# Graph attention on one core: three exact bfloat16 pieces and a selection matrix in place of eight float32 transposes

## The chip, the cores and the metric

The kernel runs on one core of one Trainium2 chip. The metric is the time of one execution on the device, in microseconds (us), as the median of several runs. A profiled execution gives one more time, with a trace of every instruction.

## The reference

The program is a small graph network: a graph convolution, a top-1 mixture of experts, a graph attention layer and a top-2 mixture of experts, each on the layer norm of x and added to x. There are 3125 nodes of 256 features and 50000 edges, sorted by destination. The change lies in the attention layer. Cut to what matters:

```python
e = x_l[src] + x_r[dst] + (ea @ W_e).reshape(-1, H, C)     # H = 4 heads, C = 64
e = jnp.where(e > 0, e, NEG_SLOPE * e)
logits = jnp.einsum('ehc,hc->eh', e, att)
m = jax.ops.segment_max(logits, dst, num_segments=N)
a = jnp.exp(logits - m[dst])
denom = jax.ops.segment_sum(a, dst, num_segments=N)
out = jax.ops.segment_sum(x_l[src] * (a / denom[dst])[..., None], dst, num_segments=N)
```

## The kernel before

The kernel is one program of several stages: it sorts the edges into tiles of 128 destination nodes, runs the convolution, the first experts, the preparation of the attention tables, the edge loop of the attention (`attend`), its finish, and the second experts. Only `attend` is touched.

`attend` works on blocks ("supers") of 256 edges that all go to one tile of 128 destinations: two halves of 128 edges (`SUB = 2`, index j), an edge on each of the 128 partitions (lanes). There are 227 blocks. The softmax is computed in one pass, with a running maximum per destination (`mrun`), and an accumulator (`acc`) that is rescaled when the maximum grows.

The blocks run as a software pipeline written out by hand: in step s every engine does work on the blocks s to s - 5, in a fixed order, straight-line code with no loop. TensorE does, in this order:

- block s - 2: the logits (L2350 to L2355), from the relu of z (`rz`), into the PSUM bank `bank_l`;
- block s - 5: the aggregation (L2362 to L2369), a product of the one-hot of destinations with the weighted values;
- block s - 1: z (L2377 to L2386), the sum of the source rows, the projected edge attributes and the destination rows, transposed so that features lie on the lanes;
- block s - 2: logits to all lanes (L2391 to L2395). For the maximum per destination, every lane (a destination) must see the logits of all 256 edges. Each head and half is a float32 transpose of one logit column that is read as 128 equal columns, so that the result has the same row on every lane: eight transposes into `ps_lb`;
- block s: transposes of the one-hot and of the edge attributes (L2400 to L2405);
- block s - 3: the maximum of each edge's destination, looked up by products with three bfloat16 pieces of the maximum (L2410 to L2414).

VectorE does in a step: the masked maximum of block s - 3 over `ps_lb` (L2430, four instructions), the exponent's argument of s - 4 (L2435), the logits `ls` of s - 2 out of PSUM with the source's part added (L2439), the one-hot of s (L2442), the new maximum of s - 3 (L2449), the weighted values `val` of s - 4 (L2452), the remainder and difference of the maximum of s - 3 (L2458, L2460), the accumulator of s - 5 (L2465), the last piece of the maximum `mlow` (L2468), and the stored maximum (L2472). ScalarE copies the one-hot and attributes out of PSUM (L2306 to L2308), rescales the accumulator (L2318), takes the exponentials (L2324, L2335), computes half of the weighted values (L2328), and the relu of z (L2340). GpSimd gathers source rows (L2290); SyncE loads edge records (L2275), ten blocks ahead.

Every handover is a semaphore (`S[...]`): the producer counts it up and the consumer's queue, which is in order, waits for a count. A few helpers appear in the code: `live(s, k, n)` says that block s - k exists, `uppers(v)` reads the upper 16 bits of each float32 as bfloat16, and `wait` skips a wait for zero.

Of the kernel before, what the change touches and what calls it, by code (L numbers as in the profile page):

```python
# [19 lines left out]
F32 = mybir.dt.float32  # L20
BF16 = mybir.dt.bfloat16
# [6 lines left out]
P = 128  # L28
# [2169 lines left out]
def attend(nc, K, A):  # L2198
# [8 lines left out]
    with ExitStack() as c:  # L2207
        def t(name, shape, dt):
            return K["sb"]("l_" + name, shape, dt, c)
# [7 lines left out]
        pen = t("pen", [P, U, SUPER], F32)  # L2217
        stk = t("stk", [STK, U, SUPER], BF16)
        rz = t("rz", [P, 2, 2, SUPER], F32)
        ls = t("ls", [P, U, SUB, HEADS], F32)  # L2220
        arg = t("arg", [P, U, SUB, HEADS], F32)
        junk = t("junk", [P, HEADS, SUPER], BF16)
        tmax, mnew, dm, cexp = (t(n, [P, U, HEADS], F32) for n in ("tmax", "mnew", "dm", "cexp"))
# [8 lines left out]
        ps_stk = bank_t[0:STK, P:2 * P].bitcast(BF16)  # L2232
        bank_l = c.enter_context(nc.psum_tensor("l_bank_l", [P, 512], F32))
        ps_lg = bank_l[:, 0:SUB * HEADS].rearrange("p (j h) -> p j h", j=SUB)
        ps_z = [c.enter_context(nc.psum_tensor(f"l_ps_z{k}", [P, 2, SUPER], F32)) for k in range(2)]
        ps_lb = c.enter_context(nc.psum_tensor("l_ps_lb", [P, HEADS, SUPER], F32))
        ps_ag = [c.enter_context(nc.psum_tensor(f"l_ps_ag{k}", [P, 512], F32)) for k in range(2)]
        ps_md = [ps[:, AGW + AUX:AGW + AUX + SUB * HEADS].rearrange("p (j h) -> p j h", j=SUB) for ps in ps_ag]
        s_ra = [sem(f"l_ra{k}") for k in range(U)]
        s_rows = K["dma_sems"]("l_rows", U)  # L2240
        names = ("hot stk_ps hot_c stk_c z rz lg ls lb tm mn mr ml dm mst c md arg a val1 val ag sc acc pb"
                 ).split()
        S = {n: sem("l_" + n) for n in names}
        LAST = 5
        WORDS = 40
# [24 lines left out]
        @block.sync  # L2270
        def _(sp):
            def load(s, u, i, _):
                wait(sp, S["ag"], s - U + 1)
                sp.nop(nofuse=True)
                sp.dma_start(ra[:, u, :, :], K["rec_a"][bass.ds(s * SUPER, SUPER), :]  # L2275
                             .rearrange("(j p) c -> p j c", p=P)).then_inc(s_ra[u], 16)
            run_straight(SUPERS, U, 0, load)
            K["clear_stale"](sp)
# [63 lines left out]

        @block.tensor
        def _(pe):
            def step(s, u, i, ctx):
                if live(s, 2, SUPERS):
                    r, v = s - 2, (u - 2) % U
                    pe.wait_ge(S["rz"], r + 1)
                    wait(pe, S["ls"], r)
                    for j in range(SUB):  # L2350
                        lg, cols = ps_lg[:, j, :], slice(j * P, (j + 1) * P)
                        for k in range(2):
                            pe.matmul(lg, rz[:, v % 2, k, cols], A["att_d"][:, k, :], start=(k == 0), stop=False)  # L2353
                        mm = pe.matmul(lg, stk[:, v, cols], A["wea_s"][:, :], start=False, stop=True)
                    mm.then_inc(S["lg"], 1)  # L2355
                if live(s, 5, SUPERS):
                    r, v = s - 5, (u - 5) % U
                    ag = ps_ag[v % 2]
                    pe.wait_ge(S["val"], r + 1)
                    pe.wait_ge(S["val1"], r + 1)  # L2360
                    wait(pe, S["acc"], r - 1)
                    for j in range(SUB):  # L2362
                        pe.matmul(ag[:, 0:AGW], hot[:, v, j, :], val[:, v % 2, j, :, :].rearrange("p h c -> p (h c)"),  # L2363
                                  start=(j == 0), stop=(j == SUB - 1))
                    for j in range(SUB):
                        mm = pe.matmul(ag[:, AGW:AGW + AUX], uppers(hot[:, v, j, :]),
                                       ra[:, v, j, A_AUX:REC_A].bitcast(BF16)[:, 0:AUX],
                                       start=(j == 0), stop=(j == SUB - 1))
                    mm.then_inc(S["ag"], 1)  # L2369
                if live(s, 1, SUPERS):  # L2370
                    r, v = s - 1, (u - 1) % U
                    b = early(pe, ctx[s - 1])
                    pe.wait_ge(S["hot_c"], 2 * r + 1)
                    pe.wait_ge(S["stk_c"], r + 1)
                    wait(pe, S["rz"], r - 1)
                    pe.wait_ge(s_rows[v], 16 * SUB * (i - (1 if u < 1 else 0)) + 16 * SUB)
                    for k in range(2):  # L2377
                        z, cols = ps_z[v % 2][:, k, :], slice(k * P, (k + 1) * P)
                        for j in range(SUB):
                            pe.matmul(z[:, j * P:(j + 1) * P], rows[:, v, j, cols], ident[:, :],  # L2380
                                      is_transpose=True, start=(j == 0), stop=False)
                        pe.matmul(z, A["we_s"][:, cols], stk[:, v, :], start=False, stop=False)
                        for piece in range(3):
                            mm = pe.matmul(z, A["xr_p"][:, bass.ds(b, 1), piece, cols].rearrange("p o d -> p (o d)"),  # L2384
                                           hot_b[:, v, :], start=False, stop=(piece == 2))
                    mm.then_inc(S["z"], 1)  # L2386
                if live(s, 2, SUPERS):
                    r, v = s - 2, (u - 2) % U
                    pe.wait_ge(S["ls"], r + 1)
                    wait(pe, S["tm"], 4 * r)  # L2390
                    for h in range(HEADS):  # L2391
                        for j in range(SUB):
                            mm = pe.transpose(ps_lb[:, h, j * P:(j + 1) * P],  # L2393
                                              ls[:, v, j, h:h + 1].to_broadcast([P, P]), ident[:, :])
                    mm.then_inc(S["lb"], 1)  # L2395
                if live(s, 0, SUPERS):
                    pe.wait_ge(S["hot"], s + 1)
                    wait(pe, S["hot_c"], 2 * s)
                    wait(pe, S["stk_c"], s)
                    for j in range(SUB):  # L2400
                        pe.transpose(ps_hot[:, j * P:(j + 1) * P], uppers(hot[:, u, j, :]), K["ident_b"][:, :])
                    for j in range(SUB):
                        mm = pe.transpose(ps_stk[:, j * P:(j + 1) * P], ra[:, u, j, A_STK:A_ONE].bitcast(BF16),
                                          K["ident_b"][:, :])
                    mm.then_inc(S["stk_ps"], 1)  # L2405
                if live(s, 3, SUPERS):
                    r, v = s - 3, (u - 3) % U
                    pe.wait_ge(S["ml"], r + 1)
                    wait(pe, S["acc"], r - 1)
                    for j in range(SUB):  # L2410
                        for n, part in enumerate((mlow[:, v, :], uppers(mrest[:, v, :]), uppers(mnew[:, v, :]))):
                            mm = pe.matmul(ps_md[v % 2][:, j, :], hot_b[:, v, j * P:(j + 1) * P], part,
                                           start=(n == 0), stop=(n == 2))
                    mm.then_inc(S["md"], 1)  # L2414
            run_straight(SUPERS, U, LAST, step, buckets(ENG.PE))

        @block.vector
        def _(dve):
            def step(s, u, i, ctx):


# [14 lines left out]
                if live(s, 2, SUPERS):  # L2436
                    r, v = s - 2, (u - 2) % U
                    dve.wait_ge(S["lg"], r + 1)
                    dve.tensor_tensor(ls[:, v, :, :], ps_lg, rows[:, v, :, D:ROW_L], ALU.add).then_inc(S["ls"], 1)  # L2439
                if live(s, 0, SUPERS):  # L2440
                    dve.wait_ge(s_ra[u], 16 * i + 16)
                    dve.tensor_tensor(hot[:, u, :, :],  # L2442
                                      K["iota_f"][:, :].rearrange("p (o n) -> p o n", o=1).to_broadcast([P, SUB, P]),
                                      ra[:, u, :, A_LOC:A_LOC + 1].to_broadcast([P, SUB, P]), ALU.is_equal
                                      ).then_inc(S["hot"], 1)
                if on3:
                    dve.wait_ge(S["tm"], 4 * r3 + 4)
                    wait(dve, S["mst"], r3)
                    dve.tensor_tensor(mnew[:, v3, :], tmax[:, v3, :], m, ALU.max).then_inc(S["mn"], 1)  # L2449
                if on4:  # L2450
                    dve.wait_ge(S["a"], r4 + 1)
                    dve.tensor_tensor(val[:, v4 % 2, 0:SUB - 1, :, 0:HC],  # L2452
                                      rows[:, v4, 0:SUB - 1, 0:D].rearrange("p j (h c) -> p j h c", h=HEADS),
                                      val[:, v4 % 2, 0:SUB - 1, :, HC:HC + 1].to_broadcast([P, SUB - 1, HEADS, HC]),
                                      ALU.mult).then_inc(S["val"], 1)
# [673 lines left out]
```

## Time and profile before

| what | value |
|---|---|
| median of 3 runs | 2783.24 us (2782.58 to 2786.66) |
| the profiled execution's own time | 2777.42 us |
| its span, first to last instruction | 2775.4 us |
| TensorE products busy | 2397.2 us (86%) |
| VectorE busy | 1882.4 us (68%) |
| ScalarE busy | 1411.9 us (51%) |
| GpSimd busy | 1270.7 us (46%) |

Times are in microseconds from the span's start unless they are marked ns. PE is TensorE's products, PEld its weight loads, which overlap them, DVE VectorE, ACT ScalarE, POOL GpSimd and SP SyncE. L2393 is line 2393 of the kernel before. The ends of matmuls are modelled and consecutive matmuls overlap, so the time that one takes up in the queue is read from start to start. The edge loop of `attend` runs from about 1286 to 2336 us.

### The profile page before, as it was taken

Reading aid. Unit: us, or ns where it says so; the run is one execution under the profiler, and the core shown is the slowest. Engines: PE = TensorE matmul, PEld = TensorE weight load, DVE = VectorE, ACT = ScalarE, POOL = GpSimd, SP = SyncE. Lnnn points to the kernel's source line nnn. Section 1 sums busy time; section 2 is a strip of 40 time slices with the busy share of each in tenths; the row PEclk is TensorE's granted clock in tenths of the full one; section 3 lists DMA queues with packets and bytes.
Section 4 is the critical chain, followed back from the end, with each engine's and each line's share of the span. In section 5 each row is a group of like instructions: output and inputs, shape, how many; then the busy total and the mean of one; then the engine's idle time right before and its main releaser. Section 6 shows DMA issues by size and latency. Waiting matters only on the chain. (4 is left out here: it accounts for less than half of the span.)

```text
span 2775.4 us, 59720 instructions
## 1 busy us (share of the span) xinstructions
PE 2397.2 (86%) x16268; PEld 1922.8 (69%) x16268; DVE 1882.4 (68%) x6985; ACT 1411.9 (51%) x4549; POOL 1270.7 (46%) x1299
## 2 busy tenths in 40 slices
PE   5985869998875998777999999999999999169994
PEld 3884537876642555445999999999999998146663
DVE  8785799999867234255666666666666676965445
ACT  1781004444421222245888888888888886611110
POOL 1236777777752775134444444444444440005441
PEclk9786679999986999888999999999999998569997
DMA  5303434443463346133222222322223244052224
GB/s 175 98 27 105 103 94 101 103 103 104 104 82 123 104 154 194 36 110 113 72 72 72 73 71 72 74 73 71 71 72 75 70 72 128 30 214 71 65 59 158
DMA packets 252542, 261.41 MB, mean 94 GB/s; under 512 B 143396, under 2 KB 202783, under 8 KB 251844
## 3 DMA queue, kind: packets, MB, share of 16 engines
q0 software_dynamic: 57344, 151.11, 20.6%
q1 hardware_dynamic: 191572, 103.26, 13.2%
q8 instruction: 146, 2.39, 0.4%
q10 hardware_dynamic: 3312, 3.28, 0.3%
q14 instruction: 168, 1.38, 0.2%
HBM read 198.46 MB, written 59.06 MB: 93 GB/s over the span
## 5 line engine op out<-in xcount | busy, mean ns | idle before, releaser
L2290 POOL DMA_INDIRECT l_rows<-xl_tab,l_ra x454 | 442.8, 975 | 572.5 <-DMA l_ra<-rec_a 481.3
L2431 DVE CUSTOM_DVE_ANT_0 l_junk<-l_ps_lb,l_pen 128x256 bf16<-128x256 f32 x908 | 331.4, 421 | 281.9 <-PE l_ps_lb L2393 281.7
L1011 POOL DMA_INDIRECT room_a<-h_tab,c_rec x432 | 440.4, 1019 | 138.9 <-issue 83.8
L1058 PE MATMUL c_ps<-room_a 128*128 128x256 f32 x864 | 312.2, 451 | 91.9 <-DVE room_a L1340 51.1
L1058 PEld LDWEIGHTS c_ps<-room_a 128*128 128x128 f32 x864 | 161.8, 211 | 192.4 <-DVE room_a L1340 126.7
L1028 ACT ACTIVATE s_cum<-iota_f,c_row_f 128x128 f32<-128x128 f32 x391 | 122.8, 389 | 314.2 <-PE c_ps_s L1096 207.8
L2363 PE MATMUL l_ps_ag<-l_val,l_hot 128*128 128x260 f32 x908 | 256.5, 405 | 0.1
L2328 ACT ACTIVATE l_val<-l_rows,l_val 128x64 f32<-128x64 f32 x908 | 241.7, 337 | 7.4
L2318 ACT ACTIVATE room_a<-room_a,l_cexp x908 | 241.3, 345 | 1.3 <-issue 1.3
L2353 PE MATMUL l_bank_l<-g_att_d,l_rz 128*128 128x4 f32 x1816 | 240.5, 253 | 0.4 <-ACT l_rz L2340 0.4
L2393 PE MATMUL l_ps_lb<-ident,l_ls 128*128 128x128 f32 x1816 | 235.3, 273 | 0.0
L1096 PE MATMUL c_ps_s<-s_cum 128*128 128x272 f32 x782 | 230.3, 392 | 0.0
L2353 PEld LDWEIGHTS l_bank_l<-g_att_d,l_rz 128*128 128x128 f32 x1816 | 225.6, 190 | 0.5 <-ACT l_rz L2340 0.5
L2384 PE MATMUL l_ps_z<-l_hot_b,g_xr_p 128*128 128x256 bf16 x1362 | 223.7, 272 | 0.0
L1347 DVE TENSOR_TENSOR x_sb<-x_sb,c_ps 128x256 f32 x432 | 179.3, 415 | 65.3 <-PE c_ps L1058 60.4
L2393 PEld LDWEIGHTS l_ps_lb<-ident,l_ls 128*128 128x128 f32 x1816 | 204.2, 137 | 2.8
L2380 PE MATMUL l_ps_z<-ident,l_rows 128*128 128x128 f32 x908 | 181.8, 282 | 4.5 <-DMA l_rows<-xl_tab,l_ra 4.5
L2340 ACT ACTIVATE l_rz<-l_ps_z 128x512 f32<-128x512 f32 x227 | 135.5, 597 | 67.1 <-PE l_ps_z L2384 67.1
L2363 PEld LDWEIGHTS l_ps_ag<-l_val,l_hot 128*128 128x128 f32 x908 | 154.9, 190 | 13.7 <-issue 0.2
L1096 PEld LDWEIGHTS c_ps_s<-s_cum 128*128 128x128 f32 x782 | 148.6, 190 | 22.2
L1340 DVE TENSOR_SCALAR room_a<-iota_f,c_rec 128x128 f32<-128x128 f32 x432 | 149.5, 346 | 11.6 <-DMA c_rec<-rec_c 9.9
L2815 ACT ACTIVATE e_room<-e_room 128x512 f32<-128x512 f32 x56 | 35.3, 630 | 236.0 <-DVE e_room L3079 236.0
(593 smaller groups left out, 5598.9 us busy)
## 6 DMA issues: line engine op xcount, KB each, us to landing
m_w<-in_L_ffn_w SPq DMA_DIRECT2D x16, 1024.0 KB, 7.9
rec_a<-room_a SPq DMA_DIRECT2D x114, 102.0 KB
l_ra<-rec_a SPq DMA_DIRECT2D x227, 51.0 KB, 2.1
e_w<-in_L_ffn_W SPq DMA_DIRECT2D x16, 512.0 KB, 12.6
l_rows<-xl_tab,l_ra POOLq DMA_INDIRECT x454
room_a<-h_tab,c_rec POOLq DMA_INDIRECT x432, 2.8
xrr_tab<-q_xrr SPq DMA_DIRECT2D x25, 256.0 KB, 2.0
f_xrr<-xrr_tab SPq DMA_DIRECT2D x5, 1280.0 KB, 13.3
```

The costliest lines, as they stand in the source:

```text
L1011: pool.indirect_dma_start(rows[:, u, :], None, K["h_tab"], bass.IndirectOffsetOnAxis(ap=rec[:, n % RSLOTS, k, 0:1].bitcast(I32), axis=0)). ...
L1058: pe.matmul(ps[s % NB][:, :], hot[:, u, :], rows[:, s % RU, :], start=True, stop=True).then_inc(s_agg, 1)
L1096: mm = pe.matmul(ps_s[g % 2][:, 0:SLOTS_A * WORDS_A], hot_r[:, k % HR, col - first, :], hot_f[:, k % HF, col - first, :, :].rearrange("p q ...
L2290: pool.indirect_dma_start(rows[:, u, j, :], None, K["xl_tab"], bass.IndirectOffsetOnAxis(ap=ra[:, u, j, A_SRC:A_SRC + 1].bitcast(I32), axi ...
L2318: ins = act.activation(head, head, ACT.Copy, scale=cexp[:, v, h:h + 1])
L2328: ins = act.activation(val[:, v % 2, last, h, 0:HC], rows[:, v, last, h * HC:(h + 1) * HC], ACT.Copy, scale=val[:, v % 2, last, h, HC:HC + 1])
L2353: pe.matmul(lg, rz[:, v % 2, k, cols], A["att_d"][:, k, :], start=(k == 0), stop=False)
L2363: pe.matmul(ag[:, 0:AGW], hot[:, v, j, :], val[:, v % 2, j, :, :].rearrange("p h c -> p (h c)"), start=(j == 0), stop=(j == SUB - 1))
L2380: pe.matmul(z[:, j * P:(j + 1) * P], rows[:, v, j, cols], ident[:, :], is_transpose=True, start=(j == 0), stop=False)
L2384: mm = pe.matmul(z, A["xr_p"][:, bass.ds(b, 1), piece, cols].rearrange("p o d -> p (o d)"), hot_b[:, v, :], start=False, stop=(piece == 2))
L2393: mm = pe.transpose(ps_lb[:, h, j * P:(j + 1) * P], ls[:, v, j, h:h + 1].to_broadcast([P, P]), ident[:, :])
L2431: dve.tensor_tensor_reduce(junk[:, h, :], ps_lb[:, h, :], pen[:, v3, :], 1.0, -3.0e38, ALU.add, ALU.max, tmax[:, v3, h:h + 1]).then_inc(S[ ...
```

## The change

The logits of a block, 128 lanes by 2 halves by 4 heads in float32, get two more float32 arrays beside them in the new tile `lsp`: the remainder after the logit's upper 16 bits, and the remainder of that after its upper 16 bits. The upper halves of the three add up to the logit. VectorE makes the two remainders right behind `ls` (tile `lsp`, index k), each with a wait for the one before. TensorE then transposes the 12 bfloat16 columns (3 pieces by 4 heads) of each half, two transposes, into 12 lanes of the bank `bank_l` (`ps_lt`); this stands behind the aggregation and ahead of z in its queue. VectorE copies the 12x256 result to `lt` (two buffers), behind the new maximum and ahead of `val` in its queue. Where the eight transposes stood, TensorE does four products of 256 columns, one for each head: a 12x128 matrix of zeros and ones (`pick`) selects the three pieces of the head, adds them and puts the sum on all 128 lanes of `ps_lb`. `pick` is built once, by three VectorE instructions at the head of its queue, and TensorE waits for it once.

```diff
-        ls = t("ls", [P, U, SUB, HEADS], F32)
+        NPC = 3
+        lsp = t("lsp", [P, U, SUB, NPC, HEADS], F32)
+        ls = lsp[:, :, :, 0, :]
+        lt = t("lt", [NPC * HEADS, 2, SUPER], BF16)
+        pick_f, pick = t("pick_f", [NPC * HEADS, HEADS], F32), t("pick", [NPC * HEADS, HEADS, P], BF16)
...
+        ps_lt = bank_l[0:NPC * HEADS, P:2 * P].bitcast(BF16)
...
         @block.tensor
         def _(pe):
+            pe.wait_ge(S["pick"], 4)
+
...
+                if live(s, 2, SUPERS):
+                    r, v = s - 2, (u - 2) % U
+                    pe.wait_ge(S["ls2"], r + 1)
+                    wait(pe, S["ltc"], r)
+                    for j in range(SUB):
+                        mm = pe.transpose(ps_lt[:, j * P:(j + 1) * P],
+                                          uppers(lsp[:, v, j, :, :].rearrange("p k h -> p (k h)")), K["ident_b"][:, :])
+                    mm.then_inc(S["lt"], 1)
                 if live(s, 1, SUPERS):
...
                     r, v = s - 2, (u - 2) % U
-                    pe.wait_ge(S["ls"], r + 1)
+                    pe.wait_ge(S["ltc"], r + 1)
                     wait(pe, S["tm"], 4 * r)
                     for h in range(HEADS):
-                        for j in range(SUB):
-                            mm = pe.transpose(ps_lb[:, h, j * P:(j + 1) * P],
-                                              ls[:, v, j, h:h + 1].to_broadcast([P, P]), ident[:, :])
+                        mm = pe.matmul(ps_lb[:, h, :], pick[:, h, :], lt[:, v % 2, :], start=True, stop=True)
                     mm.then_inc(S["lb"], 1)
...
         @block.vector
         def _(dve):
+            k0, k1, k2 = (ident[0:NPC * HEADS, k * HEADS:(k + 1) * HEADS] for k in range(NPC))
+            dve.tensor_tensor(pick_f[:, :], k0, k1, ALU.add).then_inc(S["pick"], 1)
+            dve.wait_ge(S["pick"], 1)
+            dve.tensor_tensor(pick_f[:, :], pick_f[:, :], k2, ALU.add).then_inc(S["pick"], 1)
+            dve.wait_ge(S["pick"], 2)
+            dve.tensor_copy(pick[:, :, :], pick_f[:, :].rearrange("p (h o) -> p h o", o=1)
+                            .to_broadcast([NPC * HEADS, HEADS, P])).then_inc(S["pick"], 2)
+
+            def high(v):
+                return v.bitcast(BF16).rearrange("p j (h two) -> p j h two", two=2)[:, :, :, 1]
+
...
                     dve.tensor_tensor(ls[:, v, :, :], ps_lg, rows[:, v, :, D:ROW_L], ALU.add).then_inc(S["ls"], 1)
+                    dve.wait_ge(S["ls"], r + 1)
+                    dve.tensor_tensor(lsp[:, v, :, 1, :], lsp[:, v, :, 0, :], high(lsp[:, v, :, 0, :]), ALU.subtract
+                                      ).then_inc(S["ls1"], 1)
+                    dve.wait_ge(S["ls1"], r + 1)
+                    dve.tensor_tensor(lsp[:, v, :, 2, :], lsp[:, v, :, 1, :], high(lsp[:, v, :, 1, :]), ALU.subtract
+                                      ).then_inc(S["ls2"], 1)
...
                     dve.tensor_tensor(mnew[:, v3, :], tmax[:, v3, :], m, ALU.max).then_inc(S["mn"], 1)
+                if live(s, 2, SUPERS):
+                    r, v = s - 2, (u - 2) % U
+                    dve.wait_ge(S["lt"], r + 1)
+                    wait(dve, S["lb"], r - 1)
+                    dve.tensor_copy(lt[:, v % 2, :], ps_lt).then_inc(S["ltc"], 1)
                 if on4:
```

## Rows read from the trace of the kernel before

**Rows 1.** Windows view, edge loop: stretch, length, busy of PE, PEld, DVE, ACT, POOL, clock, DMA.
```profile
1400.00:2300.00 900.00, 900.00 (x9075) 835.99 (x9074) 624.83 (x3555) 754.89 (x2766) 384.73 (x395) 1.00 0.31 72
```

**Rows 2.** Costliest groups: operation, tiles, shape, count, busy us, mean ns, idle before.
```profile
L2393 PE MATMUL l_ps_lb<-ident,l_ls 128*128 128x128 f32 x1816 | 235.3, 273 | 0.0
L2393 PEld LDWEIGHTS l_ps_lb<-ident,l_ls 128*128 128x128 f32 x1816 | 204.2, 137 | 2.8
```

**Rows 3.** Timeline of PE, one step: start, duration of the group, operation, count.
```profile
1803.33 0.49 PE L2384 MATMUL l_ps_z<-l_hot_b,g_xr_p 128*128 128x256 bf16 x3
1803.66 1.04 PE L2393 MATMUL l_ps_lb<-ident,l_ls 128*128 128x128 f32 x8
1804.53 0.28 PE L2401 MATMUL l_bank_t<-ident_b,l_hot 128*128 128x128 bf16 x2
1804.64 0.27 PE L2403 MATMUL l_bank_t<-ident_b,l_ra 128*96 128x128 bf16 x2
1804.75 0.17 PE L2412 MATMUL l_ps_ag<-l_mlow,l_hot_b 128*128 128x4 bf16 x1
...
1804.91 0.59 PE L2353 MATMUL l_bank_l<-g_att_d,l_rz 128*128 128x4 f32 x4
...
1805.85 1.12 PE L2363 MATMUL l_ps_ag<-l_val,l_hot 128*128 128x260 f32 x4
...
1806.87 0.42 PE L2380 MATMUL l_ps_z<-ident,l_rows 128*128 128x128 f32 x2
...
1808.22 1.04 PE L2393 MATMUL l_ps_lb<-ident,l_ls 128*128 128x128 f32 x8
```

**Rows 4.** Timeline of DVE, one step; in brackets idle time before and what ended it.
```profile
1800.31 0.42 DVE L2431 CUSTOM_DVE_ANT_0 l_junk<-l_ps_lb,l_pen 128x256 bf16<-128x256 f32 x1 [1.27 <-PE l_ps_lb L2393]
...
1801.69 0.16 DVE L2435 TENSOR_TENSOR l_arg<-l_ls,l_ps_ag 128x8 f32<-128x8 f32 x1
1801.77 0.16 DVE L2439 TENSOR_TENSOR l_ls<-l_bank_l,l_rows 128x8 f32<-128x8 f32 x1
1801.84 0.41 DVE L2442 TENSOR_TENSOR l_hot<-iota_f,l_ra 128x256 f32<-128x256 f32 x1
...
1803.37 0.15 DVE L2468 TENSOR_TENSOR l_mlow<-l_mrest 128x4 bf16<-128x4 f32 x1
1803.44 0.29 DVE L2472 TENSOR_SCALAR g_mrun<-l_mnew 128x4 f32 x1
1804.87 0.42 DVE L2431 CUSTOM_DVE_ANT_0 l_junk<-l_ps_lb,l_pen 128x256 bf16<-128x256 f32 x1 [1.14 <-PE l_ps_lb L2393]
```

**Rows 5.** Timeline of ACT, the same step: relu, one-hot copy, `cexp`.
```profile
1803.92 0.60 ACT L2340 ACTIVATE l_rz<-l_ps_z 128x512 f32<-128x512 f32 x1 [0.26 <-PE l_ps_z L2384]
1804.95 0.38 ACT L2306 ACTIVATE l_hot_b<-l_bank_t 128x256 bf16<-128x256 bf16 x1 [0.44 <-PE l_bank_t L2403]
...
1808.02 0.19 ACT L2335 ACTIVATE l_cexp<-l_dm 128x4 f32<-128x4 f32 x1
```

**Rows 6.** Timeline, entry of the loop: TensorE waits for the relu.
```profile
1296.57 0.60 ACT L2340 ACTIVATE l_rz<-l_ps_z 128x512 f32<-128x512 f32 x1 [6.25 <-PE l_ps_z L2384]
...
1297.21 0.52 PEld L2353 LDWEIGHTS l_bank_l<-g_att_d,l_rz 128*128 128x128 f32 x4 [0.54 <-ACT l_rz L2340]
```

**Rows 7.** Timeline of DVE in the second experts: dependent operations of 8 elements.
```profile
2467.42 0.17 DVE L2978 CAST e_cnt<-e_cnt_i 128x8 f32<-128x8 int32 x1
2467.62 0.17 DVE L2980 TENSOR_TENSOR_SCAN e_ends<-e_cnt 128x8 f32<-128x8 f32 x1
```

**Rows 8.** Costliest groups of DVE: a copy of 256 elements out of PSUM.
```profile
L3074 DVE COPY e_xint<-e_ps_t 128x256 f32<-128x256 f32 x56 | 23.2, 415 | 2.1 <-issue 1.2 <-PE e_ps_t L2870 0.8
```

**Rows 9.** Windows view, end of the first experts.
```profile
850.00:1000.00 150.00, 123.32 (x474) 75.04 (x474) 64.01 (x128) 34.02 (x59) 93.81 (x78) 0.87 0.35 114
```

**Rows 10.** Timeline, entry of the loop: first record loads, first one-hot.
```profile
1286.20 4.99 SPq L2275 DMA_DIRECT2D l_ra<-rec_a  x10
...
1288.18 0.42 DVE L2442 TENSOR_TENSOR l_hot<-iota_f,l_ra 128x256 f32<-128x256 f32 x1 [4.49 <-DMA l_ra<-rec_a]
```

More of the change, by code:

```diff
@@ L2240, in attend @@
         s_rows = K["dma_sems"]("l_rows", U)
-        names = ("hot stk_ps hot_c stk_c z rz lg ls lb tm mn mr ml dm mst c md arg a val1 val ag sc acc pb"
-                 ).split()
+        names = ("hot stk_ps hot_c stk_c z rz lg ls ls1 ls2 lt ltc lb tm mn mr ml dm mst c md arg a val1 val ag sc acc "
+                 "pb pick").split()
         S = {n: sem("l_" + n) for n in names}
```

## The prediction, made before the result was known

> **What bounds the kernel now.** I read the windows view first, for the stage that the change touches, the edge loop of `attend`. Over 900 us of it TensorE is busy for all 900, at a granted clock of 1.00; VectorE is busy 625 and ScalarE 755 [rows 1]. A full bar could hide gaps, since ends of matmuls are modelled, so the PE timeline is read next, by start times alone. From the logit products of one step to the next logit products (L2353) the starts are back to back, and one step (from L2393 at 1803.66 to L2393 at 1808.22) is 4.56 us [rows 3]. Its slots by starts: transposes to all lanes (L2393, eight of them) 0.87, transposes of the one-hot and the edge attributes (L2401, L2403) 0.22, maximum lookup (L2412) 0.16, logits (L2353, L2354) 0.94, aggregation (L2363, L2366) 1.02, z (L2380 to L2384) 1.35. Sum 4.56: TensorE never waits, and its slots set the step. The other engines wait for it: VectorE starts its maxima 0.17 us after the last transpose has ended (1804.87 against 1803.66 + 1.04) [rows 3, 4]; ScalarE's relu of z and its copy of the one-hot start as soon as TensorE has delivered [rows 5].
>
> **What the change removes.** Eight float32 transposes, 1816 / 8 = 227 times [rows 2]: 0.87 us of slots per step [rows 3].
>
> **What it adds on TensorE.** Four products of 256 columns in bfloat16, with 12 rows. The trace has no 12-row product. The nearest are the three bfloat16 products of 128 rows by 256 columns at L2384: 1803.33 to 1803.66, 0.11 each [rows 3]. Bounds: 0.11, and 0.22 if few rows cost as much as a float32 transpose pair (0.87 / 4). I take 0.11, as the shape differs in rows only: 0.44. Two bfloat16 transposes of 128 columns: L2401's two take 0.11 together (1804.53 to 1804.64) [rows 3]. TensorE's sum is then 4.56 - 0.87 + 0.44 + 0.11 = 4.24 us, if nothing else binds.
>
> **What it adds on VectorE.** Two small subtractions behind `ls`, each waiting for the one before. Small operations that wait for nothing start 0.07 to 0.08 apart (L2435, L2439, L2442) [rows 4]. Dependent ones of the same 128x8 shape start 0.20 apart (2467.42, 2467.62) [rows 7]. So `ls` to the end of the third piece is 0.20 + 0.20 + 0.16 = 0.56. The Trainium skill, page "VectorE: DVE Perf Modes", section "The DRAIN you can't avoid", says of a chain of copies that a semaphore after each one costs nothing extra; taken as a rule for these small operations it would give 0.08 + 0.08 + 0.16 = 0.32, and the forecast would move only to the first loop below. The rows here show a dependent pair 0.12 dearer, and I go by them.
>
> The copy of 12x256 bfloat16 out of PSUM: not in the trace; the nearest copy, 128x256 float32 out of PSUM, takes 0.415 [rows 8], a 128x8 operation 0.16 [rows 4]. I take 0.42, and 0.35 of it as queue time, since an independent follower starts 0.07 before the end. Building the selection matrix, three operations once, is some 1.1 us (two at 0.2, one of 512 elements under 0.7, worked out from 0.415 for 256); it falls into the 2 us in which VectorE waits for the first records (issued 1286.20, first one-hot 1288.18) [rows 10]. I cost it at nothing; without that cover it is 1.1 us in all.
>
> **What these waits do.** TensorE's queue is in order, so I lay the new step out from E, the start of its first lane product. Every new wait closes a loop that comes back to TensorE.
>
> Loop 1, through ScalarE. The last z product starts at E - 0.11 and ends at E + 0.16; relu starts 0.10 later (1803.33 + 0.49 = 1803.82, then 1803.92) and takes 0.60, ending at E + 0.86 [rows 3, 5]. TensorE takes it up 0.04 later (1296.57 + 0.60 = 1297.17, then 1297.21) [rows 6]: E + 0.90. TensorE itself gets to the logits at 0.44 + 0.22 + 0.16 = E + 0.82. Before, it got there at 0.87 + 0.22 + 0.16 = 1.25, so the relu was covered; now it is late by 0.08. Round: 0.90 + 0.94 + 1.02 + 0.11 + 1.35 = 4.32.
>
> Loop 2, through VectorE. The lane products end at E + 0.44 + 0.16 (their tail, 0.27 less the 0.11 slot) and the maxima start 0.17 later, E + 0.77. From there to `ls` is 1.46 (1800.31 to 1801.77) [rows 4], to the end of the pieces 0.56: E + 2.79; plus 0.04 to TensorE, 2.83. TensorE arrives at the transposes of the pieces at 0.90 + 0.94 + 1.02 = E + 2.86, so this is nearly a tie. If TensorE waits there, its small weight load lies bare, 0 to 0.1. Round: 2.83 + (0 to 0.10) + 0.11 + 1.35 = 4.29 to 4.39.
>
> What is queued behind the new waits: on TensorE behind the pieces stands z, and ScalarE's relu waits for it (that is in both loops). On VectorE behind the copy's wait stand `val`, `mrest`, `dm`, the accumulator and `mlow`. Pieces at E + 2.86, plus 0.11 + 0.16 + 0.17, give a copy from E + 3.30 to 3.72; the lane products don't start before E + 4.3, since z stands between, so 0.6 covers the copy and its wait. `mlow` ended 3.21 after the maxima started (1803.52 against 1800.31) [rows 4]; with 0.20 + 0.20 + 0.35 more it ends at E + 0.77 + 3.96 = 4.73, and TensorE asks for it at 4.36 + 0.44 + 0.22 = 5.02. The first maximum of the next step is due at 4.36 + 0.77 = 5.13; VectorE's queue is clear by the last operation, 3.42 + 0.75 + 0.77 = 4.94. Both are covered, by 0.2 to 0.3 us; were they not, the excess would add to the step one for one. ScalarE's chain from the one-hot copy to `cexp`'s end is 3.26 (1804.95 to 1808.02 + 0.19) [rows 5]; from E + 0.86 that is 4.12, before the next relu can start at 4.36 + 0.26.
>
> **The forecast.** The two loops stand at 4.32 and at 4.29 to 4.39; I take 4.36, which is the longer loop with about half of the bare weight load and a little over. 4.56 - 4.36 = 0.20 us a step. Steps with every part in them are 227 - 5 = 222: 44 us. The profiled execution took 2777.4 with a span of 2775.4, and becomes 2733; it lay 5.8 us under the median of the runs, 2783.2, so the median becomes 2739. With the step from 4.30 to 4.42 that is 2725 to 2752.
>
> **Rivals.**
> 1. Neither loop binds, as latencies overlap more than the rows of other places show: 4.24, 0.32 x 222 = 71 us, 2712. For it: the two loops exceed TensorE's sum by only 0.1. Against: the relu's 0.60 and its start are read in this very loop.
> 2. Loop 2 is longer: operations on the strided pieces cost more, or the wait costs more than 0.04. Each 0.1 us is 22 us. From 4.42 to 4.53 it gives 2752 to 2777; beyond some 0.2 us over my figure for loop 2 nothing of the gain is left (within 0.2%).
> 3. Slower: TensorE's granted clock drops. Where TensorE is busy 123 of 150 us, the clock was 0.87 [rows 9], a mix of 1.2 and 2.4 GHz; the edge loop is at 1.00 with no idle [rows 1]. New waits at two places could break that. At 0.87, 4.24 / 0.87 = 4.87 a step, 0.31 x 222 = 69 us longer: 2852. It decides from 4.24 / 4.56 = 0.93. Against it: the forecast step leaves TensorE idle only 0.12 of 4.36 us, under 3%. The Trainium skill, page "TensorE: Matmul & The Clock Gate", section "A second HAM failure mode: psum-queue depth-cycling", describes a kernel whose short idles between groups of matmuls made the clock swing between its two levels; by that rule this rival would hold, and rows 1 can't speak to it, as that loop had no idles.
> 4. It doesn't do what it says: a 12-row product takes 0.22. TensorE's sum is 4.24 + 0.44 = 4.68, 27 us slower: 2810.
>
> **Chances.** Forecast 0.58; rival 1, down to 2712, 0.11; rival 2 with a gain 0.15, without 0.06; rival 3 0.06; rival 4 0.04. Runs of this kernel tell about 0.2% (5.6 us) from no change. Faster 0.58 + 0.11 + 0.15 = 0.84, same 0.06, slower 0.10. The range from 2714 to 2768 holds the forecast, most of rival 1 and rival 2 up to a step of 4.49: 0.8.
>
> **What would show it.** In the profile after: lane products 0.11 apart; L2401 begins 0.44 after the first of them; starts of the logits 0.90 after it with ScalarE's relu named as what ended an idle of some 0.08; the pieces' transposes start with VectorE's second subtraction just done; the subtractions 0.20 apart; the lane products never waiting for the copy; clock 1.00. The forecast is wrong if the period is 4.24 with no idle, if the lane products wait for the copy, if the next maxima wait for VectorE itself, or if the clock leaves 1.00.

## The result, and the profile after

The changed kernel takes 2845.3 us against 2778.8 us of the kernel before on the same chips: 66.5 us longer, ratio 1.0238 (95% interval 1.0219 to 1.0256). One of its nine runs took 5787 us, for a reason that isn't known; it is not in the ratio. The forecast was 2739 us, faster, with a range of 2714 to 2768; the time lies outside it. The profiled execution took 2845.3 us. The first rows of its page, with span, busy time and share of each engine:

```profile
span 2843.4 us, 59953 instructions
...
PE 2439.0 (86%) x15814; PEld 1819.0 (64%) x15814; DVE 2003.4 (70%) x7669; ACT 1424.2 (50%) x4549; POOL 1274.4 (45%) x1299
```

The windows view of the changed kernel, columns as in [rows 1]: the steady loop, then the first 54 us of the loop in two stretches.

```profile
1400.00:2300.00 900.00, 880.48 (x8259) 701.92 (x8258) 691.61 (x3941) 726.93 (x2625) 365.09 (x375) 1.00 0.28 69
1286.00:1310.00 24.00, 15.64 (x93) 11.50 (x94) 6.62 (x32) 6.43 (x17) 16.15 (x18) 0.57 0.45 111
1310.00:1340.00 30.00, 28.92 (x223) 22.46 (x224) 18.36 (x107) 19.11 (x69) 9.70 (x10) 0.77 0.21 53
```

In the steady loop the clock is 1.00 as before. TensorE gets through 8259 products in 900 us where it did 9075 [rows 1]; as a step now has 44 of them and not 46 (eight transposes fewer, six products more), that is 188 steps where there were 197. It now shows idle time (880 of 900 us busy), but only 2%; the loss is larger than that, so most of it hides under modelled ends. From start to start of the logits a step lasts 4.797 us on average, before 4.561: 0.236 us more, over 222 steps 52 us of the 66.5. The other 14 us are not in the steady step, and 13 of them lie in the first four: from the first start of the relu to the fifth it is 27.8 us (1295.97 to 1323.80), before 14.7 (1296.57 to 1311.30). The same two first stretches in the kernel before stand at a higher clock:

```profile
1286.00:1310.00 24.00, 16.49 (x153) 15.04 (x154) 8.78 (x49) 11.22 (x33) 16.02 (x18) 0.78 0.45 109
1310.00:1340.00 30.00, 30.00 (x309) 27.96 (x308) 20.14 (x117) 24.88 (x92) 14.74 (x16) 1.00 0.34 86
```

One step, on TensorE's timeline of the changed kernel (columns as in [rows 3]; L2407 is the four lane products, L2414 and L2416 the one-hot and attribute transposes, L2360 the logits, L2370 and L2373 the aggregation, L2382 the pieces' transposes, L2395 to L2399 z):

```profile
1798.83 0.61 PE L2407 MATMUL l_ps_lb<-l_lt,l_pick 12*128 12x256 bf16 x4
1799.36 0.28 PE L2414 MATMUL l_bank_t<-ident_b,l_hot 128*128 128x128 bf16 x2
1799.48 0.28 PE L2416 MATMUL l_bank_t<-ident_b,l_ra 128*96 128x128 bf16 x2
...
1799.75 0.59 PE L2360 MATMUL l_bank_l<-g_att_d,l_rz 128*128 128x4 f32 x4
...
1800.69 1.12 PE L2370 MATMUL l_ps_ag<-l_val,l_hot 128*128 128x260 f32 x4
1801.65 0.21 PE L2373 MATMUL l_ps_ag<-l_ra,l_hot 128*128 128x49 bf16 x2
1801.80 0.28 PE L2382 MATMUL l_bank_l<-ident_b,l_lsp 128*12 128x128 bf16 x2
1802.22 0.41 PE L2395 MATMUL l_ps_z<-ident,l_rows 128*128 128x128 f32 x2
...
1803.24 0.49 PE L2399 MATMUL l_ps_z<-l_hot_b,g_xr_p 128*128 128x256 bf16 x3
1803.66 0.60 PE L2407 MATMUL l_ps_lb<-l_lt,l_pick 12*128 12x256 bf16 x4
1804.20 0.29 PE L2414 MATMUL l_bank_t<-ident_b,l_hot 128*128 128x128 bf16 x2
```

And its weight loads; the bracket is the idle time before the group:

```profile
1798.82 0.33 PEld L2407 LDWEIGHTS l_ps_lb<-l_lt,l_pick 12*128 12x128 bf16 x4 [0.21 <-issue]
1799.36 0.12 PEld L2414 LDWEIGHTS l_bank_t<-ident_b,l_hot 128*128 128x128 bf16 x2 [0.21 <-issue]
...
1801.79 0.09 PEld L2382 LDWEIGHTS l_bank_l<-ident_b,l_lsp 128*12 128x12 bf16 x2
1802.19 0.20 PEld L2395 LDWEIGHTS l_ps_z<-ident,l_rows 128*128 128x128 f32 x2 [0.30 <-issue]
```

From lane products to lane products this step is 4.83 us. The slots that the forecast took are there: lane products to L2414 0.53, of which 0.44 are four products 0.11 apart; logits 0.94; z 1.35 (1802.22 to the last z product's start plus 0.11). What is new stands between them. The lane products start 0.42 after the last group of three at L2399, whose own slots are 0.33: a gap of 0.09. L2414 starts 0.53 after four products worth 0.44: 0.09 again. At both, the weight load sat idle for 0.21 us with nothing named that it waited for. And z starts 0.42 after the pieces' transposes, whose slots are 0.11. In the means of the loop the first two are the same and the last is 0.38; the three are in nearly every one of the 188 steps. The waits view of the weight loads, 1400 to 2300 us (tile, line, what ended the wait: total us, times, longest):

```profile
PEld l_ps_z L2395 <- issue: 47.6, 184, 0.5
PEld l_bank_t L2414 <- issue: 39.6, 188, 0.2
PEld l_ps_lb L2407 <- issue: 39.5, 188, 0.2
```

VectorE's timeline of the same step:

```profile
1799.61 0.42 DVE L2455 CUSTOM_DVE_ANT_0 l_junk<-l_ps_lb,l_pen 128x256 bf16<-128x256 f32 x1 [0.85 <-PE l_ps_lb L2407]
...
1801.06 0.16 DVE L2463 TENSOR_TENSOR l_lsp<-l_bank_l,l_rows 128x8 f32<-128x8 f32 x1
1801.26 0.21 DVE L2465 TENSOR_TENSOR l_lsp<-l_lsp 128x8 f32<-128x8 f32 x1
1801.50 0.17 DVE L2468 TENSOR_TENSOR l_lsp<-l_lsp 128x8 f32<-128x8 f32 x1
...
1802.11 0.28 DVE L2484 COPY l_lt<-l_bank_l 12x256 bf16<-12x256 bf16 x1
```

The pieces end at 1801.67, 2.84 after the first lane product (mean of the loop 2.81; forecast 2.79). From there z's first weight load, at 1802.19, is 0.52 away. The pieces' transposes are not what fills that time: they start at 1801.80, and their load takes 0.09.

Two causes offered themselves. **Sizes:** the stationary operand changes between full size and 12 rows or 12 columns four times a step, and at such a change, as the idle weight loads at the lane products suggest, the next load doesn't overlap what is still running. **The queue held:** TensorE's sequencer stands at the pieces' wait, and only behind it works off what is written ahead of z: the register operations for z's tile number (`early`) and z's four waits. In the step shown, the trace has behind the pieces' end at 1801.67 two register operations (1801.72 and 1801.82), a move (1801.92) and two semaphore instructions (1802.01 and 1802.11), some 0.1 us apart, and then z's load at 1802.19. Their rows for the steady loop, in the sequencer's queue of TensorE (times as min/median/max ns):

```profile
L2269 PEldq ALU_OP  x337: 32/36/36, 1403.2 to 2295.6; - x169
L2269 PEldq MOVE  x187: 29/29/29, 1403.4 to 2295.7; - x187
```

```profile
L128 PEldq EVENT_SEMAPHORE  x1313: 51/51/51, 1400.1 to 2298.4; - x188
```

### The profile page after: what moved, and what is told of

Its sections match the earlier page's. It is cut to its first block and busy times, and to the rows that moved or that the text cites. A ratio compares the mean times of both kernels' runs of the same rounds, so it can differ in the third digit from the quotient of the medians.

```text
span 2843.4 us, 59953 instructions
## 1 busy us (share of the span) xinstructions
PE 2439.0 (86%) x15814; PEld 1819.0 (64%) x15814; DVE 2003.4 (70%) x7669; ACT 1424.2 (50%) x4549; POOL 1274.4 (45%) x1299
## 5 line engine op out<-in xcount | busy, mean ns | idle before, releaser
L2370 PE MATMUL l_ps_ag<-l_val,l_hot 128*128 128x260 f32 x908 | 258.8, 408 | 0.1
L2360 PE MATMUL l_bank_l<-g_att_d,l_rz 128*128 128x4 f32 x1816 | 243.0, 254 | 0.3 <-ACT l_rz L2345 0.3
L2360 PEld LDWEIGHTS l_bank_l<-g_att_d,l_rz 128*128 128x128 f32 x1816 | 228.1, 192 | 0.7 <-ACT l_rz L2345 0.5
L2399 PE MATMUL l_ps_z<-l_hot_b,g_xr_p 128*128 128x256 bf16 x1362 | 226.2, 274 | 0.0
L2395 PE MATMUL l_ps_z<-ident,l_rows 128*128 128x128 f32 x908 | 181.8, 282 | 27.5 <-issue 6.6
L2370 PEld LDWEIGHTS l_ps_ag<-l_val,l_hot 128*128 128x128 f32 x908 | 156.0, 192 | 14.0 <-issue 0.2
L2399 PEld LDWEIGHTS l_ps_z<-l_hot_b,g_xr_p 128*128 x1362 | 134.3, 99 | 20.0
L2395 PEld LDWEIGHTS l_ps_z<-ident,l_rows 128*128 128x128 f32 x908 | 103.4, 142 | 65.5 <-issue 62.0
```

## Experiments

All times are medians; the ratio is to the kernel before on the same chip, and the step is the mean from start to start of the logits between 1400 and 2300 us.

| run | us | ratio (95%) | step, us |
|---|---|---|---|
| changed kernel | 2845.3 | 1.0238 (1.0219 to 1.0256) | 4.797 |
| pieces_only | 2778.8 | 0.9999 (0.9978 to 1.0021) | 4.562 |
| dummy_12_rows | 2841.8 | 1.0227 (1.0205 to 1.0248) | 4.812 |
| dummy_64_rows | 2839.7 | 1.0222 (1.0189 to 1.0255) | 4.813 |
| dummy_96_rows | 2794.5 | 1.0050 (1.0032 to 1.0068) | 4.621 |
| pad_96 | 2822.9 | 1.0152 (1.0135 to 1.0169) | 4.701 |
| hoist_waits | 2834.9 | 1.0195 (1.0178 to 1.0212) | 4.745 |
| pad_hoist | 2781.6 | 0.9998 (0.9981 to 1.0015) | 4.513 |
| first_12 | 2809.5 | 1.0103 (1.0074 to 1.0133) | 4.654 |
| pad_hoist_first | 2746.1 | 0.9875 (0.9848 to 0.9901) | 4.351 |
| changed_filler | 2842.2 | 1.0234 (1.0200 to 1.0269) | 4.799 |
| best_filler | 2733.0 | 0.9831 (0.9807 to 0.9856) | 4.354 |

**The subtractions alone** (pieces_only). The kernel before with the two subtractions and their waits; the eight transposes wait for the last one.

```diff
-                    pe.wait_ge(S["ls"], r + 1)
+                    pe.wait_ge(S["ls2"], r + 1)
```

> The kernel before, with VectorE's two subtractions and their waits added and the eight float32 transposes waiting for the last of them; their results are not used. Theory A (VectorE's added work lies under TensorE's slots): no change, 2780 us, step 4.56. Rival D (VectorE's longer chain is a loss by itself): 0.1 to 0.2 us a step, 2800 to 2825 us.

Step 4.562, no change: where z stands between `ls` and its use, VectorE's part costs nothing.

**The price of a size change alone** (dummy_12_rows). The kernel before with one more product a step of 4 columns between z and the float32 transposes. Its result is not used.

```diff
+                    pe.matmul(bank_l[:, 256:260], K["ident_b"][0:12, :], K["ident_b"][0:12, 0:4], start=True, stop=True)
```

> The kernel before, with one more product in each step, between z and the float32 transposes: 12 rows, 128 by 4, bfloat16, of constants, into PSUM that nobody reads, no new wait. Theory A and B: its own slot of 0.025 us and two changes of operand size at 0.09 each, 0.2 us x 227 = 46 us more than the kernel before, about 2824 us. Rival C (a small operand costs nothing, the gaps in the changed kernel come from its waits): 0.025 x 227 = 6 us, about 2785 us.

The other two (dummy_96_rows, dummy_64_rows) have 96 and 64 rows in place of 12. The edit for 96, against the run with 12:

```diff
-                    pe.matmul(bank_l[:, 256:260], K["ident_b"][0:12, :], K["ident_b"][0:12, 0:4], start=True, stop=True)
+                    pe.matmul(bank_l[:, 256:260], K["ident_b"][0:96, :], K["ident_b"][0:96, 0:4], start=True, stop=True)
```

> The kernel before with the extra product of the earlier dummy run, now with 96 rows in place of 12. Theory A (the cost is the change of operand size): only its slot of 0.025 us is left, 2786 us. Rival (any extra product at that place costs this much, by breaking the row of float32 transposes): as with 12 rows, 2842 us.

> The same with 64 rows. If only the smallest operands have the gap: 2786 us; if anything that fits in half the rows has it: 2842 us.

TensorE's timeline with 12 rows:

```profile
1802.50 0.49 PE L2384 MATMUL l_ps_z<-l_hot_b,g_xr_p 128*128 128x256 bf16 x3
1802.92 0.17 PE L2391 MATMUL l_bank_l<-ident_b 12*128 12x4 bf16 x1
1803.02 1.09 PE L2394 MATMUL l_ps_lb<-ident,l_ls 128*128 128x128 f32 x8
1803.95 0.28 PE L2402 MATMUL l_bank_t<-ident_b,l_hot 128*128 128x128 bf16 x2
```

and with 96 rows:

```profile
1804.71 0.49 PE L2384 MATMUL l_ps_z<-l_hot_b,g_xr_p 128*128 128x256 bf16 x3
1805.04 0.17 PE L2391 MATMUL l_bank_l<-ident_b 96*128 96x4 bf16 x1
1805.07 1.07 PE L2394 MATMUL l_ps_lb<-ident,l_ls 128*128 128x128 f32 x8
1805.97 0.27 PE L2402 MATMUL l_bank_t<-ident_b,l_hot 128*128 128x128 bf16 x2
```

With 96 rows the product starts 0.33 after z's last group and takes a slot of 0.03; the step grows by 0.06. With 12 rows it starts 0.42 after, and the transposes 0.10 behind it: the step grows by 0.25, where about 0.2 was expected (2841.8 us for some 2824). The row of float32 transposes is 0.03 longer with 96 rows as well (0.90 where it was 0.87 [rows 3]), and no run shows why. Taking the 96-row product as the price of any product at that place, two changes of size cost 0.25 - 0.06 = 0.19 us, 0.10 each, with the waits left as they were. 64 rows cost the same as 12, and the gap behind z is 0.09 ahead of this product of 4 columns as it is ahead of the lane products of 256.

**Sizes taken out of the changed kernel** (pad_96). The pieces' tile gets 24 groups of columns in place of 3 (the rest zeros), so that the transposes load 96 columns and the lane products 96 rows. What is computed stays the same.

```diff
-        lsp = t("lsp", [P, U, SUB, NPC, HEADS], F32)
+        NPAD_C = 24
+        lsp = t("lsp", [P, U, SUB, NPAD_C, HEADS], F32)
...
+            pool.memset(lsp[:, :, :, NPC:NPAD_C, :], 0.0).then_inc(S["pad"], 1)
```

> The pieces' tile is widened from 12 to 96 columns, zeros behind the 12, so that the transposes load 96 columns and the lane products have 96 rows, as the products of 96 rows that TensorE already does in this loop with no gap. Nothing else changes, above all not the waits. Theory A (two causes: a gap of some 0.09 us at each of four changes between a small and a full stationary operand, and, on the loop through VectorE, some 0.5 us in which TensorE's sequencer, held by the wait for the pieces, works off register operations and waits before it can start z): the gaps go, but only the one between z and the lane products lay on the loop that binds, so the step falls from 4.80 to 4.70 us, about 2823 us in all. Theory B (the gaps at small operands are the whole loss): the step falls to the forecast's 4.36, about 2740 us.

Step 4.701, as expected: 0.10 of the 0.24 is gone, and the idle of the weight loads at the lane products and at the one-hot transposes with it. Removing four gaps returned the price of one, so something else holds the step.

**The queue taken out of the changed kernel** (hoist_waits; with the padding too, pad_hoist). The register operations and waits of z are written ahead of the pieces' wait.

```diff
+                if live(s, 1, SUPERS):
+                    r, v = s - 1, (u - 1) % U
+                    b = early(pe, ctx[s - 1])
+                    pe.wait_ge(S["hot_c"], 2 * r + 1)
+                    pe.wait_ge(S["stk_c"], r + 1)
+                    wait(pe, S["rz"], r - 1)
+                    pe.wait_ge(s_rows[v], 16 * SUB * (i - (1 if u < 1 else 0)) + 16 * SUB)
                 if live(s, 2, SUPERS):
...
-                    b = early(pe, ctx[s - 1])
-                    pe.wait_ge(S["hot_c"], 2 * r + 1)
```

> The 12-column pieces stay. On TensorE the register operations of z's tile number and z's four waits move ahead of the wait for the pieces. Theory A: z starts as soon as the pieces' transposes have drained, 0.15 us earlier, and TensorE's own slots with the four gaps bind: step 4.63 to 4.66 us, about 2812 us. Theory B (only the gaps): no change, 2845 us.

> Both edits. Theory A: neither loss is left and the forecast's loops bind, 4.32 to 4.39 us a step, 2732 to 2750 us (up to 13 us more if the clock falls once at the entry as in the changed kernel). Theory B: the same as with the padding alone, about 2740 us, so that the moved waits bring nothing on top.

Both moved the right way and both missed: 4.745 where 4.63 to 4.66 was expected, and, with the padding too, 4.513 for 4.32 to 4.39. VectorE's timeline of hoist_waits has the last subtraction here:

```profile
1803.54 0.17 DVE L2470 TENSOR_TENSOR l_lsp<-l_lsp 128x8 f32<-128x8 f32 x1
```

and its weight loads follow like this:

```profile
1803.93 0.12 PEld L2389 LDWEIGHTS l_bank_l<-ident_b,l_lsp 128*12 128x12 bf16 x2
1804.16 0.20 PEld L2397 LDWEIGHTS l_ps_z<-ident,l_rows 128*128 128x128 f32 x2
```

By their loads z now follows the transposes at 0.23, but the transposes themselves start 0.22 after the pieces' end (1803.71): part of the hold has moved ahead of them. In the sequencer's records of this run two semaphore instructions still stand between the pieces' end and the load (1803.75 and 1803.85, the load at 1803.93). Between them they have four of the waits, the pieces' among them; the load itself carries one other.

**The pieces' wait written first** (pad_hoist_first). The same, with the padding, with the pieces' wait as the first of the group; the records then show the load carrying it, and the others done before.

```diff
+                if live(s, 2, SUPERS):
+                    pe.wait_ge(S["ls2"], s - 1)
+                if live(s, 1, SUPERS):
+                    r, v = s - 1, (u - 1) % U
                     pe.wait_ge(S["hot_c"], 2 * r + 1)
...
-                    pe.wait_ge(S["ls2"], r + 1)
                     wait(pe, S["ltc"], r)
```

> As with both edits (padding, and z's register operations and waits ahead of the pieces), but the wait for the pieces is written first among the waits, so that the weight load itself carries it and the other waits are worked off before it. In the run with both edits two waiting instructions of the sequencer came between the last piece and its weight load, 0.25 us from the piece's end to its transpose. Theory A (the sequencer's work behind the hold is what is left of the loss): the transposes start when TensorE's slots reach them, 1.98 us after the logits instead of 2.14, step 4.35 us, 0.21 x 222 = 46 us under the kernel before: 2734 us, up to 2750 if the clock rises late at the entry. Rival D (VectorE's added work is what is left): no change, step 4.51, 2780 us.

The last (first_12) is this order with 12 columns, without the padding:

> The order of waits of the best run so far, but with the 12-column pieces of the change. Theory A: the sequencer no longer adds anything and TensorE's slots with their four gaps set the step: 4.24 + 0.42 = 4.66 us, 0.10 x 222 = 22 us over the kernel before, and some 13 us for the late clock at the entry: 2815 us. Rival (the gaps only showed because TensorE was waiting anyway): as with the padding, 2746 us.

Steps 4.351 and 4.654, both as expected. One step of pad_hoist_first on TensorE (here L2415 is the lane products, L2364 the logits, L2395 the pieces, L2403 z's start):

```profile
1802.11 0.60 PE L2415 MATMUL l_ps_lb<-l_lt,l_pick 96*128 96x256 bf16 x4
1802.54 0.28 PE L2422 MATMUL l_bank_t<-ident_b,l_hot 128*128 128x128 bf16 x2
...
1803.01 0.61 PE L2364 MATMUL l_bank_l<-g_att_d,l_rz 128*128 128x4 f32 x4
...
1804.94 0.21 PE L2377 MATMUL l_ps_ag<-l_ra,l_hot 128*128 128x49 bf16 x2
1804.99 0.29 PE L2395 MATMUL l_bank_l<-ident_b,l_lsp 128*96 128x128 bf16 x2
1805.12 0.39 PE L2403 MATMUL l_ps_z<-ident,l_rows 128*128 128x128 f32 x2
...
1806.45 0.60 PE L2415 MATMUL l_ps_lb<-l_lt,l_pick 96*128 96x256 bf16 x4
```

and ScalarE's relu in it:

```profile
1802.37 0.60 ACT L2348 ACTIVATE l_rz<-l_ps_z 128x512 f32<-128x512 f32 x1 [0.38 <-PE l_ps_z L2407]
```

and of the pieces, VectorE's last subtraction and z's first weight load:

```profile
1804.74 0.17 DVE L2476 TENSOR_TENSOR l_lsp<-l_lsp 128x8 f32<-128x8 f32 x1
```

```profile
1805.07 0.20 PEld L2403 LDWEIGHTS l_ps_z<-ident,l_rows 128*128 128x128 f32 x2
```

From the pieces' end (1804.91) to z's load it is now 0.16, where it was 0.52; in the means of the loop 0.17, against 0.51 in pad_96, which has the same sizes. What the register operations and what the waits cost of this was not taken apart. The relu ends at 1802.97 and the logits start at 1803.01, 0.90 after the lane products; z follows the pieces at 0.13; the lane products stand 0.43 before L2422, without a gap. The step is 4.34.

With this the four combinations explain one another, as the longer of two limits. TensorE's own slots are 4.24 by the forecast's sum, with the four size changes 4.65 (first_12). The loop through VectorE is 2.81 to the pieces' end, then 0.52 to z's load and 0.03 to its product, 1.35 of z: 4.71 (pad_96 measured 4.701), and with the size change ahead of the lane products, 0.09, 4.80 (the changed kernel, 4.797). With both causes gone the step falls to 4.351. One cause removed returns 0.10 or 0.14, both together 0.45.

**The entry** (best_filler on pad_hoist_first, changed_filler on the changed kernel). The last question was the 14 us outside the step. Unused products into the z bank (32 before the first z, 8 in each of the next five steps), to keep TensorE at work in the first steps:

```diff
+                for _ in range(32 if s == 1 else 8 if 2 <= s <= 6 else 0):
+                    pe.matmul(ps_z[(s - 1) % 2][:, 0, 0:P], K["ident_b"][:, :], K["ident_b"][:, :], start=True, stop=True)
```

> The best run so far with products whose results nobody uses in the first steps of the edge loop (32 ahead of the first z, 8 ahead of the pieces in each of the next five steps), where TensorE otherwise waits. Theory E (the clock falls back to 1.2 GHz for some 20 us at the entry, as the new waits are bare there, and that costs 10 to 13 us): the clock rises once and stays, 2734 us. Rival (the missing 13 us lie elsewhere): 2746 us or a little more.

> The changed kernel as it was, with the same products in its first steps. Theory E: 10 to 13 us less than the changed kernel, 2833 us, its steps unchanged at 4.80. Rival: 2845 us.

Windows of pad_hoist_first, then of best_filler, then of changed_filler:

```profile
1286.00:1310.00 24.00, 13.09 (x79) 10.81 (x80) 6.70 (x29) 6.27 (x15) 15.57 (x17) 0.57 0.47 118
1310.00:1340.00 30.00, 29.34 (x248) 25.87 (x247) 20.74 (x119) 21.55 (x77) 12.51 (x14) 0.78 0.25 65
```

```profile
1286.00:1310.00 24.00, 17.42 (x183) 15.71 (x184) 9.77 (x48) 9.22 (x24) 16.33 (x18) 0.82 0.43 107
1310.00:1340.00 30.00, 30.00 (x313) 27.17 (x311) 25.09 (x144) 26.62 (x97) 15.72 (x17) 1.00 0.35 87
```

```profile
1310.00:1340.00 30.00, 29.34 (x239) 22.78 (x240) 18.52 (x107) 19.72 (x72) 10.91 (x12) 0.83 0.23 60
```

On top of pad_hoist_first the filler holds the clock at 1.00 from 1310 on, the step stays (4.354), and the median falls by 13 us, from 2746.1 to 2733.0. The two ran on different chips, and the intervals of their ratios still overlap a little. The profiled executions differ by 8.3 us, and between first and last relu by 6.6 (990.9 and 984.3), all of it in the first steps: the first four take 25.1 us without the filler and 17.6 with it. So half of the 13 is seen there; the rest is not placed. In the changed kernel the clock is 0.50, the lower level, from 1300 to 1323 us, after 1.00 from 1296.3 to 1299.5 with TensorE busy for 2.2 of those 3.2 us. The same filler raised it only in part (0.83 from 1310 on) and gave 3 us, not the 12 expected, and the first four steps took 25.2 us instead of 27.8. That 13 of its 14 us lie at the entry is shown; how much of them the clock costs, and how much the new waits while the pipeline fills, stays open.

best_filler is the best version: 46 us less than the kernel before, 112 less than the changed kernel.

## Why the prediction was wrong, step by step

- **What bounds the kernel: right.** TensorE's slots set the step before.
- **Costs on TensorE: the first step that failed.** Four products take 0.44 and two transposes 0.11, so rival 4 fell. But "the shape differs in rows only" was the wrong reason: the price is not in the product, but in what stands beside it. The sum of 4.24 put four size changes at nothing; they cost 0.41, and it was 4.65. With this alone (first_12) the kernel is slower than before. The Trainium skill, page "TensorEngine Tiling (Array Packing)", section "Key Properties", says of tiling modes: "Changing tiling mode (not just tile) drains the TensorE". The section "Available Configurations" of that page lists modes of 64 and 32 rows. The runs here fit that (12 and 64 rows cost 0.10 us a change, 96 rows none of it); that a small operand counts as such a mode is a reading, and no run shows it directly.
- **Costs on VectorE: right or on the safe side.** The subtractions start 0.20 and 0.24 apart in the step shown, 0.20 by forecast; the copy took 0.28 and not 0.42, and nothing waited for it. The Trainium skill, page "VectorE: DVE Perf Modes", section "The DRAIN you can't avoid", says of a chain of copies that a semaphore after each costs nothing extra. For these small operations the trace differs, as the rows of the kernel before did: a dependent one started 0.20 behind, not 0.08.
- **Loop 1: right.** It shows undisturbed in pad_hoist_first: logits at 0.90 by forecast and by trace, step 4.34 for 4.32.
- **Loop 2: the second step that failed, and the one that set the step.** Its way to the pieces' end was right (2.81 for 2.79). The way from there to z was put at 0.04, a bare load of 0 to 0.10 and two transposes of 0.11: 0.15 to 0.25. It measured 0.55, of which 0.52 to z's load. The prediction let only z stand behind the new wait; in the queue stood z's register operations and waits too, which cost nothing where TensorE isn't held: in the kernel before they stand at the same place, and its slots are back to back. With the size change behind z the loop is 4.80, not 4.29 to 4.39, and sets the step. That is rival 2 in its kind, 0.4 us over where it was thought through up to 0.2. With this alone (pad_96, 4.701) the kernel is slower than before, too.
- **Rival 3, the clock: not in the loop, but at its entry.** The steady loop stays at 1.00 with TensorE 880 of 900 us busy. In its first 54 us the clock was lower than before, and the prediction, which multiplied the steady step by 222, had no term for this stretch.
- **Building the selection matrix: covered**, as said: it ends at 1286.57, and the first one-hot starts at 1287.64.

The forecast gain of 0.20 us a step was there to be had, but in another kernel: with the padding and the new order of waits it is 0.21 (pad_hoist_first, 4.56 to 4.35). That this kernel with the filler takes 2733 us, near the 2739 that was forecast, doesn't bear out the forecast for the change as it was.

## What to carry to other kernels

Cost a product by its neighbours too: if its stationary operand is much smaller than theirs (here 64 or 12 rows, or 12 columns, among operands of 128), pad it (96 was enough here), or price each change. Where a wait is put on TensorE, list everything that the queue holds behind it, register operations and other waits included, and write these ahead of it, with the late wait first, which here made it the one that the load carries. When one repair returns little, look for the second limit before giving up the change: here two repairs brought 0.10 and 0.14 alone and 0.45 together.

## What the runs showed of the hardware

A change between a stationary operand of 96 or more rows and one of 64 or 12 cost about 0.10 us (the dummy runs), seen in the changed kernel as 0.21 us of idle weight loads and 0.09 us between products. Register operations of 29 to 36 ns and semaphore instructions of 51 ns, which no engine's busy time counts, started some 0.1 us apart and together cost 0.34 us once the queue had been held (0.51 in pad_96 against 0.17 in pad_hoist_first from the pieces' end to z's load). At the entry of the loop the clock, a mix of its levels of 1.2 and 2.4 GHz, stood at 0.57 in the changed kernel and in pad_hoist_first, with TensorE busy for 13 to 16 of 24 us, and at 0.78 in the kernel before, with 16.5; in the next 30 us it was 1.00 in the two kernels shown whose TensorE was busy for all of them, and 0.77 to 0.83 in the three others.
